# Two attention and FFN layers on one core: row scales of the first FFN's gate and up moved into f32 weights, token scales into Silu and the product

## The chip, the cores and the metric
One core of a Trainium2 chip runs the whole program in one launch. The metric is device time in microseconds (us). Five engines work side by side, each through its own list of instructions, and wait for each other on semaphores: TensorE (PE, matrix products and transposes into PSUM; PEld are its weight loads), VectorE (DVE), ScalarE (ACT), GpSimd (POOL) and SyncE (SP, which issues most of the DMAs).

## What is computed
Four sequences of 256 tokens of width 256 (1024 tokens) pass two layers, each an attention over a context of 64 positions per sequence and an FFN, each with a layer norm ahead and a sum behind:

```python
x = x + _L0_xattn_ref(_layernorm(x), ctx_2048, itok, W_kvc, ...)   # 16 heads, low-rank, rotary
x = x + _L0_ffn_ref(_layernorm(x), w_gate, w_up, w_down, ...)      # fp8-quantised, inner width 704
x = x + _L1_xattn_ref(_layernorm(x), ctx_2048, mask)               # one head
x = x + _L1_ffn_ref(_layernorm(x), gate_w, w_gate, ...)            # 64 experts, 6 per token, and a shared one
```

The change is in the second line. There, tokens and weights are put on an fp8 grid, with a scale per token and per weight row, and the scales are multiplied back:

```python
def _qlinear(qx, scale_x, scale, W, idx, out_idx=None):
    Wr = W[:, idx]
    w_scale = jnp.max(jnp.abs(Wr), axis=1, keepdims=True) / FP8_MAX
    qw = _fp8(Wr / w_scale)
    y = qx * scale_x @ (qw * w_scale).T * scale
qx, sx, sc = _reorder_quantize_x(xf, up_reorder_index)
g = _qlinear(qx, sx, sc, w_gate, ...)
u = _qlinear(qx, sx, sc, w_up, ...)
t = jax.nn.silu(g) * u
qt, st, sct = _reorder_quantize_x(t, down_reorder_index)
y = _qlinear(qt, st, sct, w_down, down_reorder_index)
```

## The kernel before
The order of the work is written out by hand, engine by engine, with semaphores. A batch is one sequence: 256 tokens, worked on as two tiles t of 128 tokens. Stages follow each other: first attention, fp8 FFN, second attention, expert FFN.

**Weights of the fp8 FFN.** During the first attention POOL, ACT and DVE put the three weights on the fp8 grid, in bf16 (`grid_q` counts them; `mag` is their work buffer). Row scales go to memory and come back spread over all partitions as `fg_row`, `fu_row`, `fd_row` (`row_in`). In the last batch of the first attention PE turns the weights (`turn_ffn_weights`, L657) and ACT copies gate and up out of PSUM to `fgT`, `fuT` in bf16, multiplied by `cnt_u` (`turned_weights`, L1077), and down to `fdT` (`turned_down`).

**Tokens.** DVE `token_range` finds the token scales (`scale_of`), ACT `token_scaled` and DVE `token_grid` round the tokens, PE `turn_tokens` turns them, ACT `turned_tokens` copies them to `qT`, in bf16.

**A batch of the FFN.** PE `inner(b)` (L736) forms gate and up of both tiles, each pair in three PSUM banks. DVE `gate(b)` (L1447) multiplies both by token scale and row scale on the way out of PSUM, L1452 into `gs` and L1453 into `us`. ACT applies Silu to `gs` (L1135). DVE `forward(b)` (L1505) multiplies `gs` by `us` (L1511), finds the scale of each token (L1513 to L1516), ACT scales (L1140, L1141), DVE rounds to `tb` (L1519, L1522). PE `down(b)` (L781) turns `tb` (L786), ACT copies it (L1145), PE multiplies by `fdT` (L791), DVE scales (L1539) and adds to x (L1543), then `stats`.

**What sets the order.** `inner(b + 1)` runs while DVE still works on batch b, since `us` frees the banks early (`b_us`). DVE does gate(b + 1) between its roundings of batch b and the token range of batch b + 2. The middle batches stand in a loop (`Fori`) on each engine. When the last `us` is out (`b_us`), PE turns the first tokens of the second attention (`context_turn`, L756) and forms scores (L765); ACT copies them (`context_turned`, L1167) ahead of the last batch's `forward`.

Of the kernel before, what the change touches and what calls it, by code (L numbers as in the profile page):

```python
# [13 lines left out]
ALU = mybir.AluOpType  # L14
# [87 lines left out]
def mega_kernel(nc, x_d, ctx_d, seg_d, msk_d, wkvc_d, wdq_d, wuq_d, wqr_d, wuk_d, wkr_d, wuv_d, wo_d,  # L102
# [7 lines left out]
    with ExitStack() as ctx:  # L110
# [39 lines left out]
        slot5 = sb("slot5", [P, 2 * KD * I1 // 2 + J1 * D // 2 + 2 * I1 + 2 * D])  # L150
# [8 lines left out]
        fgT = part(slot5, 0, I1).bitcast(BF16).rearrange("p (k i) -> p k i", k=KD)  # L159
        fuT = part(slot5, I1, I1).bitcast(BF16).rearrange("p (k i) -> p k i", k=KD)  # L160
        fdT = part(slot5, 2 * I1, J1 * D // 2, C1).bitcast(BF16).rearrange("p (j n) -> p j n", j=J1)
        at5 = 2 * I1 + J1 * D // 2
        fg_row = part(slot5, at5, I1)
        fu_row = part(slot5, at5 + I1, I1)
        fd_row = part(slot5, at5 + 2 * I1, D)
        up_used = part(slot5, at5 + 2 * I1 + D, D)
# [3 lines left out]
        mag = sb("mag", [P, J1 * D])  # L170
        at4 = B * SK // P * D + I1 + KD * I1
# [76 lines left out]
        qT = take_raw(KD * S // 2).bitcast(BF16).rearrange("p (k t) -> p k t", k=KD)  # L248
# [6 lines left out]
        def scale_of(b):  # L255

            return sx[:, TB:2 * TB] if isinstance(b, int) and b == 0 else sx[:, 0:TB]
# [71 lines left out]
        FFN_EV = 2 * KD + J1  # L329
# [3 lines left out]
        def _(sp):  # L333
# [23 lines left out]
            for name in ("a_PTp", "a_op", "a_x", "b_gs", "b_us", "b_qTp", "b_t", "b_tTp", "b_tb",  # L357
                         "b_yp", "d_acc", "d_kept", "d_posp", "d_shTp", "d_shd", "e_add", "e_h", "e_mid",
                         "e_yw"):
                sp.sem_inc(on(name), 1)  # L360
# [6 lines left out]
            for m, row in enumerate((fg_row, fu_row, fd_row)):  # L367
# [147 lines left out]
        def _(pe):  # L515
# [141 lines left out]
            def turn_ffn_weights():  # L657
# [10 lines left out]
                pe.wait_ge(on("wT_ev"), KD)  # L668
# [16 lines left out]
            def attend(b, ahead):  # L685
# [24 lines left out]
                if not ahead and stop >= "B":  # L710
                    pe.wait_ge(on("wT_ev"), 2 * KD)
                    turn_tokens(0, 2)
# [19 lines left out]
            if stop >= "B":  # L732

                cuts = [(0, 512), (512, I1), (I1, 1024), (1024, 2 * I1)]

                def inner(b):  # L736

                    for t in range(TB):
                        pe.wait_ge(on("b_qT"), b * TB + (t + 1))
                        if not (isinstance(b, int) and b == 0):  # L740
                            pe.wait_ge(on("b_us"), b * TB + ((t + 1 - TB) + 1))
                        for lo, hi in cuts:
                            w, at_w = (fgT, lo) if lo < I1 else (fuT, lo - I1)
                            for k in range(KD):
                                ins = mm(PS[:, 1536 * t + lo:1536 * t + hi], qT[:, k, t * P:(t + 1) * P],  # L745
                                         w[:, k, at_w:at_w + hi - lo], start=(k == 0), stop=(k == KD - 1))
# [34 lines left out]
                def down(b, beside=False):  # L781
                    for t in range(TB):
# [4 lines left out]
                        ins.then_inc(on("b_tTp"), 1)  # L787
                    for t in range(TB):
# [4 lines left out]
                    if beside:  # L793
                        context_turn(2)
                        context_read(0)
                    pe.wait_ge(on("b_x"), b * TB + TB)


                pe.wait_ge(on("wT_ev"), FFN_EV)
# [4 lines left out]
                inner(1)  # L804
                with pe.Fori(0, B - 2) as b:
                    down(b)
                    turn_tokens(b + 2, 6)
                    inner(b + 2)
                down(B - 2)
# [12 lines left out]
                down(B - 1, stop >= "C")  # L822
# [151 lines left out]
        def _(act):  # L974
# [73 lines left out]
            def attend(b, ahead):  # L1048
# [6 lines left out]
                else:  # L1055
                    for kk in range(KD):
# [639 lines left out]
```

## Time and profile before
| | us |
|---|---|
| median of 3 runs | 423.22 |
| lowest and highest | 420.73, 426.98 |
| the profiled execution | 421.84 |
| its span, first to last instruction | 419.9 |
| busy in it: PE, DVE, ACT, POOL | 341.3, 283.9, 194.0, 109.0 |
| mean granted TensorE clock | 0.881 |

Busy times are sums over stages with different limits, so they don't tell what sets the time in one of them. The first attention reaches to about 170 us, the fp8 FFN from there to about 245 us, the second attention to about 262 us, and the expert FFN to the end. A granted clock of 1.00 is TensorE's level of 2.4 GHz, 0.50 that of 1.2 GHz; a value between them is a stretch in which it changed.

### The profile page before, as it was taken

The page shows a single profiled execution, that of the slowest core. Times are in us where ns is not written, and L with a number is a line of the kernel's source. Part 1 is how long each engine was busy: PE and PEld are TensorE (multiplying, and loading weights), DVE is VectorE, ACT ScalarE, POOL GpSimd, SP SyncE. Part 2 cuts the span into 40 slices and gives each one's busy share as a digit, 9 for nine tenths or more (in the row PEclk, how much of TensorE's full clock was granted, in tenths as well). Part 3 has the DMA queues.
Part 4 walks back from the last instruction along what each step waited for, and adds up shares of the span by engine and source line. Part 5 has one row for each costly group of instructions (what it writes and reads, how often), then busy time and mean ns, then how long its engine had stood idle before and what let it go on. Part 6 is the DMA issues. An engine that isn't in the chain of part 4 may idle for free.

```text
span 419.9 us, 6816 instructions
## 1 busy us (share of the span) xinstructions
PE 341.3 (81%) x2408; PEld 235.5 (56%) x2411; DVE 283.9 (68%) x651; ACT 194.0 (46%) x450; POOL 109.0 (26%) x159
## 2 busy tenths in 40 slices
PE   4688978997889957654446796999989999998696
PEld 2564545775758745332224674677655666554364
DVE  1499996978988574899999975677753444433233
ACT  2464488769657296263643631344422223322120
POOL 2357705959380000000000101322241111110000
PEclk9998999899999998855665555699999999999989
DMA  8997001200000000599970052000016999999943
GB/s 186 300 263 177 19 1 3 81 0 0 1 0 0 2 0 0 175 281 255 253 183 0 2 176 55 26 27 27 0 52 211 298 303 284 259 255 261 274 92 101
DMA packets 43426, 51.21 MB, mean 122 GB/s; under 512 B 6278, under 2 KB 40998, under 8 KB 43174
## 3 DMA queue, kind: packets, MB, share of 16 engines
q1 hardware_dynamic: 41782, 47.17, 43.8%
q0 software_dynamic: 1616, 3.68, 3.5%
q8 instruction: 17, 0.28, 0.3%
q14 instruction: 11, 0.09, 0.1%
HBM read 48.73 MB, written 2.10 MB: 121 GB/s over the span
## 4 chain that ended last, share of the span: by engine, by line
PE 50%; DVE 29%; ACT 9%; issue 7%; DMA 3%; SPq 1%; DVEq 0%; ACTq 0%
PE PS L919 11%; PE PS L941 5%; PE PS L846 5%; ACT arena L1039 4%; PE PS L654 3%; PE PS L692 3%; PE PS L698 3%; DMA x<-in_x 2%; PE PS L959 2%; PE PS L963 2%; PE PS L870 2%; PE PS L778 2%; DVE arena L1513 2%; DVE arena L1519 2%; DVE cnt_d L1307 2%
## 5 line engine op out<-in xcount | busy, mean ns | idle before, releaser
L919 PE MATMUL PS<-arena 128*128 128x256 bf16 x432 | 53.5, 276 | 0.0
L919 PEld LDWEIGHTS PS<-arena 128*128 128x128 bf16 x432 | 42.7, 99 | 5.4 <-issue 0.4
L480 POOL TENSOR_TENSOR rstd<-ve,cst 128x2 f32 x12 | 8.7, 735 | 132.8 <-DVE ve L1257 132.8
L1039 ACT ACTIVATE arena<-PS,arena 128x64 f32<-128x64 f32 x128 | 27.4, 369 | 19.8 <-DVE arena L1385 19.8
L1652 DVE TENSOR_SCALAR arena<-PS,wslot 128x256 f32<-128x256 f32 x16 | 7.7, 484 | 40.0 <-PE PS L963 40.0
L509 POOL DMA_INDIRECT arena<-xn_scratch,toki x17 | 16.7, 982 | 59.1 <-PE PS L929 51.7
L654 PE MATMUL PS<-arena 128*128 (+1 forms) x128 | 30.4, 397 | 0.3 <-ACT arena L1046 0.3
L654 PEld LDWEIGHTS PS<-arena 128*128 128x128 f32 x128 | 25.1, 199 | 4.2 <-issue 0.6
L1229 ACT CAST arena<-arena 128x256 bf16<-128x256 f32 x16 | 6.5, 404 | 42.0 <-DVE arena L1652 42.0
L981 ACT COPY arena<-PS 128x512 f32<-128x512 f32 (+3 forms) x33 | 17.5, 556 | 13.3 <-PE PS L563 5.2
L846 PE MATMUL PS<-arena,xT 128*128 128x352 f32 x64 | 22.5, 507 | 0.9 <-issue 0.9
L941 PE MATMUL PS<-arena 128*32 128x352 f32 x192 | 17.2, 476 | 5.9 <-issue 5.4
L698 PEld LDWEIGHTS PS<-arena 128*128 128x128 f32 x128 | 16.8, 191 | 5.8 <-issue 5.3
L641 PE MATMUL PS<-arena 96*128 96x256 f32 x64 | 17.1, 421 | 1.9 <-ACT arena L1024 1.9
L745 PE MATMUL PS<-slot,raw 128*128 128x192 bf16 (+3 forms) x61 | 14.9, 419 | 4.5 <-DVE x L1408 3.0
L786 PE MATMUL PS<-identb,arena 128*88 128x128 bf16 x64 | 7.3, 281 | 13.2 <-DVE arena L1522 13.2
L692 PE MATMUL PS<-arena 96*128 (+1 forms) x32 | 16.8, 605 | 1.4 <-ACT arena L981 1.0
L846 PEld LDWEIGHTS PS<-arena,xT 128*128 128x128 f32 x64 | 13.0, 210 | 7.9 <-issue 3.0
L1384 DVE TENSOR_REDUCE arena<-PS 128x16 f32<-128x1024 f32 x8 | 9.8, 1225 | 11.3 <-PE PS L698 11.3
L698 PE MATMUL PS<-arena 128*128 (+1 forms) x128 | 16.8, 274 | 0.0
L615 PE MATMUL PS<-arena 64*64 64x256 f32 x128 | 15.3, 382 | 1.4 <-ACT arena L981 1.4
L641 PEld LDWEIGHTS PS<-arena 96*128 96x128 f32 x64 | 12.8, 208 | 6.2 <-ACT arena L1024 3.2
(271 smaller groups left out, 810.7 us busy)
## 6 DMA issues: line engine op xcount, KB each, us to landing
arena<-in_L_ffn_w_gate SPq DMA_DIRECT2D x12, 704.0 KB, 11.3
arena<-in_L_ffn_w_up SPq DMA_DIRECT2D x12, 704.0 KB, 13.0
arena<-in_L_ffn_w_down SPq DMA_DIRECT2D x12, 448.0 KB, 12.1
arena<-in_L_ffn_w_down SPq DMA_DIRECT2D x24, 128.0 KB, 10.8
slot<-in_L_ffn_w_gate SPq DMA_DIRECT2D x4, 704.0 KB, 11.6
slot<-in_L_ffn_w_up SPq DMA_DIRECT2D x4, 704.0 KB, 13.3
arena<-in_L_xattn_W_o SPq DMA_DIRECT2D x1, 2048.0 KB, 17.2
slot<-in_L_ffn_w_down SPq DMA_DIRECT2D x4, 448.0 KB, 11.9
```

Source lines behind the costliest of these rows:

```text
L509: po.indirect_dma_start(xs[:, g % RING, :], None, xn_d, bass.IndirectOffsetOnAxis(ap=toki[:, g % NG:g % NG + 1], axis=0)).then_inc(on(f"xs ...
L615: ins = mm(o[h, i2 * D:(i2 + 1) * D], kvc[h, b * SK:(b + 1) * SK], M[h, 2 * r2 + i2, :], start=True, stop=True)
L641: ins = mm(bank(k)[:, i * S:(i + 1) * S], wqr[:, 2 * k + i, 1, :], qcT, start=True, stop=True)
L654: ins = mm(bank(5 + 2 * t)[:, 0:D], PT[:, t, r, :], G[:, ds(b, 1), r, :].squeeze(1), start=(r == 0), stop=(r == 7))
L692: mm(o, qcT[:, t * P:(t + 1) * P], U[:, ds(b, 1), h8 * 512:(h8 + 1) * 512].squeeze(1), start=True, stop=False, skip_group_check=True)
L698: ins = mm(o[:, i * P:(i + 1) * P], qcs[:, 4 * h8 + i, t * P:(t + 1) * P], KR[:, ds(b, 1), :].squeeze(1), start=False, stop=(i == 3), skip ...
L745: ins = mm(PS[:, 1536 * t + lo:1536 * t + hi], qT[:, k, t * P:(t + 1) * P], w[:, k, at_w:at_w + hi - lo], start=(k == 0), stop=(k == KD - 1))
L846: ins = mm(o[:, 0:IS], xT[:, k, t * P:(t + 1) * P], sgu[:, a, k, :], start=(k == 0), stop=(k == KD - 1))
L919: ins = mm(PS[:, n * D:(n + 1) * D], DT[:, u, n * P:(n + 1) * P], ysp[:, u, q, :], start=False, stop=False, skip_group_check=True)
L941: ins = mm(bank(5)[j * CAP:(j + 1) * CAP, 0:2 * IE].rearrange("p (a i) -> p a i", a=2), bT[:, u, k, j * CAP:(j + 1) * CAP], ring_gu[slot][ ...
L981: cp(out, in_).then_inc(on("w_ev"), 1)
L1039: ins = fn(sc[:, t, h, :], s[:, h, :], ACT.Exp, bias=nmax[:, t, h:h + 1])
```

## The change
Gate and up weights are multiplied by their row scales when they are evicted from PSUM, and stay in f32, twice as large; the turned tokens `qT` become f32 too, so `inner` is an f32 product. The eviction moves from ACT to DVE, as a product with two factors, and PE's waits for it move from `wT_ev` to `b_w`. `fg_row` and `fu_row` now lie in `mag`, so SP waits for the third weight grid before it loads them.

In the FFN, Silu reads PSUM and takes the token scale as its own scale; the product reads up from PSUM and multiplies by the token scale and by Silu's result, into `gs`. DVE's `gate` is gone. The banks come free with the product (`b_t`), no longer with `us`. PE's `inner` is cut in pieces, and the transposes of the batch before stand between gate and up of the second tile. All loops of this stage are written out.

```diff
-        fgT = part(slot5, 0, I1).bitcast(BF16).rearrange("p (k i) -> p k i", k=KD)
+        fgT = part(slot5, 0, KD * I1).rearrange("p (k i) -> p k i", k=KD)
...
+        fg_row = part(mag, 0, I1)
+        fu_row = part(mag, I1, I1)
...
-        qT = take_raw(KD * S // 2).bitcast(BF16).rearrange("p (k t) -> p k t", k=KD)
+        qT = part(mag, 2 * I1, KD * S).rearrange("p (k t) -> p k t", k=KD)
...
+            for m, row in ((2, fd_row), (0, fg_row), (1, fu_row)):
+                if m == 0:
+                    sp.wait_ge(on("grid_q"), 3)
...
+                def inner(b, t, cuts):
+
+                    if cuts is not up_cuts:
                         pe.wait_ge(on("b_qT"), b * TB + (t + 1))
...
+                        if b:
+                            pe.wait_ge(on("b_t"), (b - 1) * TB + (t + 2))
...
-                inner(0)
+                for t in range(TB):
+                    inner(0, t, gate_cuts + up_cuts)
                 turn_tokens(1, 6)
...
+                for b in range(B - 1):
+                    inner(b + 1, 0, gate_cuts + up_cuts)
+                    inner(b + 1, 1, gate_cuts)
+                    down_turn(b)
+                    inner(b + 1, 1, up_cuts)
+                    down_out(b)
+                    pe.wait_ge(on("b_x"), b * TB + TB)
+                    if b < B - 2:
+                        turn_tokens(b + 2, 6)
                 if stop >= "C":
                     pe.wait_ge(on("late_in"), 96)
-                    pe.wait_ge(on("b_us"), 1 + B * TB)
+                    pe.wait_ge(on("b_t"), 1 + B * TB)
...
                 def gate(b, t):
-                    act.wait_ge(on("b_gs"), b * TB + (t + 2))
-                    fn(gs[:, t], gs[:, t], ACT.Silu).then_inc(on("b_sg"), 1)
+                    act.wait_ge(on("b_gup"), b * TB + (t + 1))
+                    act.wait_ge(on("b_tb"), max(b * TB + (t + 1 - TB), 0) + 1)
+                    fn(gs[:, t], PS[:, 1536 * t:1536 * t + I1], ACT.Silu, scale=scale_of(b)[:, t:t + 1]).then_inc(on("b_sg"), 1)
...
+            def turned_weights(m, out, row):
+
+                v.wait_ge(on("row_in"), 48)
+                for kk in range(KD):
+                    v.wait_ge(on("wT_mm"), m * KD + kk + 1)
+                    stt(out[:, kk, :], bank(m * KD + kk).bitcast(BF16)[:, 0:I1], cnt_u[:, kk:kk + 1], row[:, :],
+                        ALU.mult, ALU.mult).then_inc(on("b_w"), 1)
...
-                        v.wait_ge(on("b_us"), b * TB + (t + 2))
-                        tt(gs[:, t], gs[:, t], us[:, t], ALU.mult).then_inc(on("b_t"), 1)
+                        stt(gs[:, t], PS[:, 1536 * t + I1:1536 * t + 2 * I1], scale_of(b)[:, t:t + 1], gs[:, t],
+                            ALU.mult, ALU.mult).then_inc(on("b_t"), 1)
```

PE's list, one middle batch of the FFN (before, from the loop: L786 and L791 are the transposes and the product of down, L682 the turned tokens, L745 gate and up):

```order
L786 MATMUL PS<-identb,arena 88x128 x8
L783 REGISTER_ALU
L786 MATMUL PS<-identb,arena 88x128 x8
L789 REGISTER_ALU
L791 MATMUL PS<-slot,arena 128x256 x16
L679 ISA
L682 MATMUL PS<-identb,raw 128x128 x2
L679 REGISTER_ALU
L682 MATMUL PS<-identb,raw 128x128 x2
L745 MATMUL PS<-slot,raw 128x512 x2
L745 MATMUL PS<-slot,raw 128x192 x2
L745 MATMUL PS<-slot,raw 128x320 x2
```

The same place in the changed kernel, where L746 is gate and up, L788 and L795 the transposes and the product of down:

```order
L682 MATMUL PS<-identb,raw 128x128 x4
L746 MATMUL PS<-slot,mag 128x512 x2
L746 MATMUL PS<-slot,mag 128x192 x2
L746 MATMUL PS<-slot,mag 128x320 x2
L746 MATMUL PS<-slot,mag 128x384 x2
L746 MATMUL PS<-slot,mag 128x512 x2
L746 MATMUL PS<-slot,mag 128x192 x2
L788 MATMUL PS<-identb,arena 88x128 x16
L746 MATMUL PS<-slot,mag 128x320 x2
L746 MATMUL PS<-slot,mag 128x384 x2
L795 MATMUL PS<-slot,arena 128x256 x16
```

Gate and up of the next batch now stand ahead of the transposes and the product of down of this batch, not behind them in the loop's turn.

ACT's list of the changed kernel, from the end of the third batch into the last (L1138 is Silu, L1150 copies the turned `tb`, L1173 copies the second attention's turned tokens, L1143 and L1144 scale for the rounding):

```order
L1138 ACTIVATE arena<-PS,arena 128x704 [waits b_tb,b_gup]
L1150 COPY arena<-PS 88x1024 [waits b_yp,b_tTp] x2
L1138 ACTIVATE arena<-PS,arena 128x704 [waits b_tb,b_gup]
L1173 COPY raw<-PS 128x512 [waits c_xTp] x2
L1143 ACTIVATE arena<-arena 128x704 [waits b_tq]
L1144 ACTIVATE arena<-arena 128x704
L1143 ACTIVATE arena<-arena 128x704 [waits b_tq]
L1144 ACTIVATE arena<-arena 128x704
L1150 COPY arena<-PS 88x1024 [waits b_yp,b_tTp] x2
```

The two copies stand where they stood, ahead of the last batch's scalings; what moved is PE's transposes that they wait for, from `b_us` to the last `b_t`.

DVE's list of the changed kernel in the last batch of the first attention (L1398 and L1408 belong to the softmax, L1389 is the eviction of the turned weights, L1365 begins the token range):

```order
L1398 TENSOR_REDUCE arena<-PS 128x16
L1399 TENSOR_SCALAR arena<-arena 128x16
L1389 SCALAR_TENSOR_TENSOR slot<-PS,cnt_u,mag 128x704 x2
L1408 TENSOR_REDUCE arena<-arena 128x16
L1409 RECIPROCAL arena<-arena 128x16
L1410 TENSOR_TENSOR arena<-arena 128x1024
L1408 TENSOR_REDUCE arena<-arena 128x16
L1409 RECIPROCAL arena<-arena 128x16
L1410 TENSOR_TENSOR arena<-arena 128x1024
L1389 SCALAR_TENSOR_TENSOR slot<-PS,cnt_u,mag 128x704 x2
L1365 SCALAR_TENSOR_TENSOR raw<-x,mv,slot 128x256 x2
```

The two pairs of L1389 are new in this list; without them the order is that of before.

## Rows read from the trace of the kernel before

**Rows 1.** The page, TensorE's granted clock in 40 slices of 10.5 us.
```profile
PEclk9998999899999998855665555699999999999989
```

**Rows 2.** One batch of the FFN by engine: busy us, instructions, granted clock, DMA.
```profile
175.70:194.70 19.00, 7.33 (x44) 4.68 (x42) 17.86 (x43) 8.93 (x13) 0.72 (x1) 0.62 1.04 261
```

**Rows 3.** Chain of waits, 140 to 275 us: start, us, engine, tile, line.
```profile
175.73 0.89 DVE arena L1511
...
194.70 0.90 DVE arena L1511
...
213.76 0.81 DVE arena L1511
...
230.71 0.90 DVE arena L1511
...
239.01 1.08 PE PS L786 x8
```

**Rows 4.** Groups by line, 176 to 214 us: count | busy us, mean ns.
```profile
L1135 ACT ACTIVATE arena<-arena 128x704 f32<-128x704 f32 x5 | 3.9, 789 | 1.6 <-DVE arena L1452 1.5
...
L1453 DVE SCALAR_TENSOR_TENSOR arena<-PS,arena,slot 128x704 f32<-128x704 f32 x4 | 3.8, 940 | 0.0
```

**Rows 5.** Timeline, DVE: start, us, instructions; a token grid, the adds to x.
```profile
193.23 0.76 DVE L1372 SCALAR_TENSOR_TENSOR raw<-raw 128x256 f32<-128x256 f32 x2
...
228.56 0.76 DVE L1543 TENSOR_TENSOR x<-x,arena 128x256 f32<-128x256 f32 x2
```

**Rows 6.** Timeline, PE, in the expert FFN: L846 and the instruction behind it.
```profile
277.18 4.98 PE L846 MATMUL PS<-arena,xT 128*128 128x352 f32 x16
281.99 0.60 PE L626 MATMUL PS<-cst,xnb 128*128 128x128 f32 x4
```

**Rows 7.** Timeline, PE: gate and up of batches 0, 1, 2 and 3.
```profile
170.04 3.93 PE L745 MATMUL PS<-slot,raw 128*128 128x512 bf16 x15 [3.01 <-DVE x L1408]
...
174.54 2.77 PE L745 MATMUL PS<-slot,raw 128*128 128x512 bf16 x16 [0.35 <-ACT raw L1130]
...
195.76 4.47 PE L745 MATMUL PS<-slot,raw 128*128 128x512 bf16 x15 [0.53 <-ACT raw L1130]
...
214.74 3.77 PE L745 MATMUL PS<-slot,raw 128*128 128x512 bf16 x15 [0.53 <-ACT raw L1130]
```

**Rows 8.** Timeline, PE: transposes of one half of t at full clock.
```profile
201.19 0.64 PE L786 MATMUL PS<-identb,arena 128*88 128x128 bf16 x8 [0.95 <-DVE arena L1522]
```

**Rows 9.** Stretches of 1 us: length, PE busy (records), granted clock, DMA.
```profile
173.00:174.00 1.00, 1.00 (x11) 0.86 0.93 327
...
180.00:181.00 1.00, 0.00 (x0) 0.55 1.12 248
...
200.00:201.00 1.00, 0.24 (x1) 0.71 1.12 225
...
217.00:218.00 1.00, 1.00 (x6) 0.68 0.39 123
```

**Rows 10.** Timeline, end of the first attention: third weight grid, evictions, token range, table load.
```profile
119.90 3.70 POOL L475 TENSOR_TENSOR arena<-slot,mag 128x352 bf16<-128x352 f32 x4
...
147.23 1.70 ACT L1079 ACTIVATE slot<-PS,cnt_u 128x704 bf16<-128x704 bf16 x2
...
154.91 0.87 DVE L1359 SCALAR_TENSOR_TENSOR raw<-x,mv,slot 128x256 f32<-128x256 f32 x2
...
158.28 1.28 ACT L1153 ACT_TABLE_LOAD   x1
```

**Rows 11.** The line L368 that loads the row scales, from issue to landing.
```profile
DMA to landing us min/median/max: 3.4/3.7/4.0
```

**Rows 12.** Timeline, entry to the last batch: second attention's turn, its copy, scaling.
```profile
229.38 1.97 PE L756 MATMUL PS<-cst,mag 128*128 128x128 f32 x8 [2.92 <-DVE x L1543]
...
231.38 0.58 ACT L1167 COPY raw<-PS 128x512 f32<-128x512 f32 x1 [0.27 <-PE PS L756]
...
233.14 0.88 ACT L1140 ACTIVATE arena<-arena 128x704 f32<-128x704 f32 x1 [1.17 <-DVE arena L1516]
```

More of the change, by code:

```diff
@@ L255, in scale_of @@
         def scale_of(b):
[L257 removed]
+            return sx[:, b % 2 * TB:(b % 2 + 1) * TB]
         st = take(8)
@@ L732, in _ @@
             if stop >= "B":
-                cuts = [(0, 512), (512, I1), (I1, 1024), (1024, 2 * I1)]
-                def inner(b):
-                    for t in range(TB):
+                gate_cuts = [(0, 512), (512, I1)]
+                up_cuts = [(I1, 1024), (1024, 2 * I1)]
+                def inner(b, t, cuts):
+                    if cuts is not up_cuts:
                         pe.wait_ge(on("b_qT"), b * TB + (t + 1))
[L740 to L746, printed above, removed]
+                        if b:
+                            pe.wait_ge(on("b_t"), (b - 1) * TB + (t + 2))
+                    for lo, hi in cuts:
+                        w, at_w = (fgT, lo) if lo < I1 else (fuT, lo - I1)
+                        for k in range(KD):
+                            ins = mm(PS[:, 1536 * t + lo:1536 * t + hi], qT[:, k, t * P:(t + 1) * P],
+                                     w[:, k, at_w:at_w + hi - lo], start=(k == 0), stop=(k == KD - 1))
+                    if cuts is not gate_cuts:
                         ins.then_inc(on("b_gup"), 1)
@@ L821, in _ @@
                     ins.then_inc(on("gw_mm"), 1)
-                down(B - 1, stop >= "C")
+                down_turn(B - 1)
+                down_out(B - 1)
+                if stop >= "C":
+                    context_turn(2)
+                    context_read(0)
+                pe.wait_ge(on("b_x"), NT)
                 if stop >= "C":
@@ L1074, in attend @@
                     swap(b + 1, 3)
-            def turned_weights(m, out, kk):
-                act.wait_ge(on("wT_mm"), m * KD + kk + 1)
-                fn(out[:, kk, :], bank(m * KD + kk).bitcast(BF16)[:, 0:I1], ACT.Copy, scale=cnt_u[:, kk:kk + 1]).then_inc(on("wT_ev"), 1)
             def turned_down(first, last):
@@ L1141, in forward @@
                         fn(us[:, t], gs[:, t], ACT.Copy, scale=t_inv[:, t:t + 1]).then_inc(on("b_tm"), 1)
+                    if ahead:
+                        gate(b + 1, 0)
                     for t in range(TB):
@@ L1145, in forward @@
                         cp(tT[:, t].rearrange("p j q -> p (j q)"), bank(6 + t).bitcast(BF16)[0:C1, :]).then_inc(on("b_tT"), 1)
-                        if ahead:
-                            gate(b + 1, t)
                     if ahead > 1:
                         token_scaled(b + 2)
+                    if ahead:
+                        gate(b + 1, 1)
+                    if ahead > 1:
                         turned_tokens(b + 2, 6)
@@ L1158, in _ @@
                         turned_tokens(0, 2)
-                turned_tokens(1, 6)
                 for t in range(TB):
                     gate(0, t)
-                with act.Fori(0, B - 2) as b:
+                turned_tokens(1, 6)
+                for b in range(B - 2):
                     forward(b, 2)
@@ L1388, in attend @@
                         normalise(b + 1, 0, "a_xn")
+                if not ahead:
+                    turned_weights(0, fgT, fg_row)
                 for t in range(TB):
@@ L1445, in _ @@
             if stop >= "B":
-                v.wait_ge(on("row_in"), 48)
-                def gate(b):
-                    for t in range(TB):
-                        v.wait_ge(on("b_gup"), b * TB + (t + 1))
-                        if not (isinstance(b, int) and b == 0):
-                            v.wait_ge(on("b_tb"), b * TB + ((t + 1 - TB) + 1))
-                        stt(gs[:, t], PS[:, 1536 * t:1536 * t + I1], scale_of(b)[:, t:t + 1], fg_row[:, :], ALU.mult, ALU.mult).then_inc(on("b_gs"), 1)
-                        stt(us[:, t], PS[:, 1536 * t + I1:1536 * t + 2 * I1], scale_of(b)[:, t:t + 1], fu_row[:, :], ALU.mult, ALU.mult
-                            ).then_inc(on("b_us"), 1)
                 def context_mask():
@@ L1522, in forward @@
                         stt(tb[:, t], tmag[:, t], SUB, gs[:, t], ALU.max, ALU.subtract, reverse1=True).then_inc(on("b_tb"), 1)
-                    if ahead:
-                        gate(b + 1)
                     if ahead > 1:
@@ L1548, in forward @@
                         token_grid(b + 2)
-                gate(0)
-                with v.Fori(0, B - 2) as b:
-                    ch.enter(b, 6 + TB + 5 + 1 + 3 + 1)
+                for b in range(B - 2):
                     forward(b, 2)
-                ch.leave(B - 2)
                 forward(B - 2, 1)
```

44 lines of the change are left out of this document (14 added, 30 removed).

## The prediction
> **What bounds the kernel now.** I read the page's clock line first [rows 1]: TensorE (PE) runs at full clock almost everywhere, and near half only in slices 17 to 25, about 168 to 262 us: the fp8 FFN and the second attention. The whole change lies there or in the 25 us ahead of it. The table by stretches then says who sets the pace in the FFN: in one batch of 19.00 us VectorE (DVE) is busy 17.86 us, PE 7.33, ScalarE (ACT) 8.93 [rows 2]. The chain of waits agrees [rows 3]: the product of gate and up (L1511) opens each batch, at 175.73, 194.70, 213.76 (I use 213.7) and 230.71 us, and from there on nearly every step is DVE's until PE takes over at 239.01. So the batches take 18.97, 19.0 and 17.0 us, DVE is full, and PE waits for it. I count from these four moments, P0 to P3, of the profiled execution: its time is 421.84 us, and the median of the runs, 423.22, lies 1.4 above it. A measurement can tell about 2% here.
>
> **What DVE is freed of.** Per 128 tokens the two multiplications by token scale and row scale go (L1452, L1453), 0.94 us each [rows 4]. They follow each other by some 0.86 us (on the chain of waits the second counts 0.86), so a batch loses 4 x 0.86 = 3.44 us of DVE work. The product becomes a scaled product that reads PSUM: not in the trace, bounded by 0.90 (the product now [rows 3]) and 0.94 (L1453); I take 0.94. Silu reads PSUM instead of SBUF; now 0.79 us [rows 4]; I take 0.85, between 0.79 and 0.94. Loops become straight code: there, the adds to x begin at 228.56, take 0.76, and the next product follows 1.39 us after their end; a token grid between adds 1.47 (193.23 to 194.70) [rows 3, 5], together 2.9, and I use that. If DVE stayed the bound, a batch would take 19.0 - 3.4 = 15.5 us.
>
> **What PE is given.** The gate and up products become f32. For 128 tokens they stream 2 x 1408 = 2816 columns through weights of 128x128. L846, in the last FFN, is the same case by chance: f32, eight products of 352 columns, 2816 in all. At full clock (2.4 GHz) its 16 records run from 277.18 until PE's next instruction at 281.99 us: 4.81 us [rows 6]. So a batch's gate and up take 9.62 us at full clock and twice that at half; the bf16 ones of a whole batch take 2.8 to 4.5 us now, the longer ones partly at half clock [rows 7].
>
> PE's new order within a batch, counted from P: gate and up of the next batch's tokens 0, 4.81; gate of its tokens 1, 2.40; transposes of this batch's t, 1.1 (0.64 for each half, overlapping [rows 8]); up of tokens 1, 2.40; down product, 16 times 256 columns of bf16 at 2.4 GHz, 1.7, I take 1.8. Sum 12.5 us. It starts 1.05 after P, as now (195.76 - 194.70 [rows 3, 7]), since the transposed tokens come only then.
>
> **The clock.** PE's clock falls when it idles: its work ends at 177.3 us, and from about 180.1 the clock is half. It comes back late: work from 170.04, full at about 173.28; from 195.76, full at about 200.58; from 214.74, full at about 217.64 [rows 7, 9]. That is 3.2, 4.8 and 2.9 us at half, mean 3.65, so each cold start loses 1.83 us. In the new order PE idles from the end of the down product until the next tokens come, some 5 us with four small transposes in between, so I charge cold starts to gate and up of batches 0, 2 and 3 (batch 1 follows batch 0 after 1.3 us).
>
> The Trainium skill, "TensorE: Matmul & The Clock Gate", Part 1, says that for modelling the ramp penalty is under 1% of a typical span. By my rows three ramps are 5.5 us, 1.3%; by the page's sentence the sum below would be smaller by those 5.5 us.
>
> **The sum, step by step.**
> - End of the first attention. Evicting the turned weights moves from ACT (pairs of 1.70 us [rows 10]) to DVE (pairs of 1.8). The first pair delays DVE's softmax sums by 1.8 us; after the second the token range starts at 157.0 instead of 154.91 and is ready at 159.2. But ACT is later than that: its table load starts at 158.28 and its token scaling at 159.81 [rows 10]. ACT loses the evictions but now waits for PE's turned probabilities, and comes to the table load at about 158.4. Cost **0.1**, hidden by ACT's chain; without this cover it would be 2.1. The row scales wait for the third weight grid, which POOL ends at 123.6 us [rows 10], and land in some 3.7 us [rows 11], long before DVE wants them at 147.9: nothing.
> - Batch 0. Its gate and up start at 170.15: tokens 0 are done 4.81 + 1.83 later, 176.8; tokens 1 at 181.6; Silu, so their product at 182.45; 2.3 us on (reduction and scales) the rounding starts, at 184.75. Now the second product is at 178.05 and the rounding at 180.35: **+4.4**.
> - P1. ACT turns the next tokens after Silu, PE restarts at 182.9 and takes 12.5, to 195.4; then scaling and adds 1.3, then 2.9: P1 = 199.6, now 194.70: **+0.5**, 4.9 in all. The rounding is ready at 188.4, before PE asks for it.
> - P2. 1.05 + 1.83 + 12.5 + 1.3 + 2.9 = 19.6 against 19.0: **+0.6**. What DVE saves it spends waiting: it comes to the down product's result at P + 10.4 and gets the second half at P + 15.4.
> - P3. 1.05 + 1.83 + 12.5 + 1.3 + 1.4 = 18.1 against 17.0: **+1.1**.
> - Last batch. PE's turn of the second attention's tokens (L756) waits, now, until the last up is out of PSUM, and runs before P3: at 229.38, with its ACT copies over at 231.96 [rows 12]. Afterwards it waits for the last product, P3 + 3.25, since that frees the banks. ACT's queue has the two copies ahead of the last batch's roundings. Copies are over 2.58 us after L756's start, so at P3 + 5.9; now ACT starts these roundings at P3 + 2.43 (233.14 [rows 12]). Tokens 0 go from 5.9 to 7.6, tokens 1 to 9.2, DVE ends at P3 + 11.2 instead of 8.24: **+2.95**, and the chain behind (PE at 239.01 now [rows 3]) starts that much later.
>
> Sum 0.1 + 4.4 + 0.5 + 0.6 + 1.1 + 2.95 = 9.65, of which 0.1 is in the 170.15 already: **9.6 us**, so 431.4 against 421.84, or 432.8 above the median. I forecast **432.0 us**, between the two. I see nothing behind that takes the delay up: the chain goes on from there through PE, ACT and DVE.
>
> **Rivals.**
> - *The clock does not fall between batches, or is back at once.* Then 3 x 1.83 = 5.5 us go: 421.84 + 4.1 = 425.9, on the median 427.3. For it: PE works on through more of each batch than now. Against: idle stretches of 3 us cost the clock already [rows 7, 9]. It is what the page's sentence comes to. Chance 0.22.
> - *DVE stays the bound and the change pays.* PE's block and its 1.05 us would have to fit before DVE asks for the down product at P + 10.4: gate and up of a batch in at most about 6.5 us rather than 9.62. Then three batches save 3.44 each, batch 0 starts 1.2 late and the last batch's queue costs 2.95: 421.84 - 10.3 + 4.2 = 415.7. Against it stands L846, with the same columns and type. Chance 0.06.
> - *The clock stays at half through the FFN,* as for most of slices 17 to 25 now. Then PE needs 18.8 for gate and up, 2.2 and 3.6 for the rest, 24.6 us a batch: P1 comes 25 late, P2 36, P3 47, and the time is about 472 us. For it: half clock there today although PE is busy half the time. Against: in slice 26, where L846 starts, the clock is full again [rows 1]. Chance 0.07.
> - *The edit moves nothing:* PE's longer block takes just what DVE gives back, and ACT's copies come in time, about 422. That needs the first two rivals halfway. Chance 0.05.
>
> **How the numbers follow.** My case has 0.60. Its own range is 428.5 to 436: cold starts of 2.9 to 4.8 us (1.5 either way on three), PSUM reads (0.5), the last batch's queue 0.5 either way, and 1.4 for the median. The range that leaves out no more than 2 in 10 reaches down over the first rival: 424.5 to 437. Slower by over 2% (above 431.7) is some four fifths of my case and the half clock, 0.55; within 2% the rest of it, the clock that does not fall and no effect, 0.41; faster by over 2% (below 414.8) 0.04.
>
> **What would show it.** Right: DVE idle for 4 to 5 us a batch just ahead of its scaling of the down product, ended by PE; gate and up at about 4.8 us for 128 tokens once the clock is full; the first rounding 4.4 us later; batches of 19 to 20 us although DVE has less to do; ACT's last roundings right behind its two copies. Wrong: batches of 15.5 us with DVE full (the second rival), records of double length through the whole FFN (the third), full clock at each batch's start (the first), or roundings of the last batch that start before the copies.

## The result, and the profile after

| | before | changed |
|---|---|---|
| median of 4 runs, us | 421.98 | 432.53 |
| lowest and highest | 419.08, 426.98 | 431.14, 435.72 |
| profiled execution, its span | 421.84, 419.9 | 435.72, 433.8 |
| mean granted clock | 0.881 | 0.913 |

The ratio of the changed kernel's time to the one before is 1.027 (1.023 to 1.032): slower by 10.55 us in the medians. The profiled execution of the changed kernel is the longest of its four; a second profile of each kernel stands in the first table of the experiments. Medians are of all runs of a kernel, but ratios and comparisons leave out runs more than 1.5% above the fastest of their kernel, among them the profiled ones of bf16, filler and two parts, so of these three profiles only the stretches up to the last rounding of the FFN (Q below) are used.

Four lines from the page of the changed kernel: busy time by engine, the granted clock in 40 slices of 10.8 us, the share of each engine in the chain that ended last, and the group of gate and up.

```profile
PE 365.1 (84%) x2475; PEld 252.8 (58%) x2475; DVE 274.4 (63%) x639; ACT 191.5 (44%) x446; POOL 109.3 (25%) x159
PEclk9998999999989969996969555799999999996989
PE 61%; DVE 21%; ACT 7%; issue 6%; DMA 2%; SPq 1%; DVEq 0%; ACTq 0%
L746 PE MATMUL PS<-slot,mag 128*128 128x512 f32 (+3 forms) x128 | 43.9, 501 | 4.8 <-DVE x L1424 2.7
```

DVE lost 9.5 us of work in all (283.9 before) and PE got 23.8 more, with 43.9 us in gate and up (L746); 61% of the chain that ended last is PE's. This comes although its clock stands higher than before: where [rows 1] has a row of fives and sixes from slice 17 on (slices counted from 0), there are now single sixes between nines, and fives only from slice 22 (239 us), in the last batch and the second attention. The kernel is slower with a faster clock, so the clock is not the cause by itself. A table by engine as in [rows 2], for one later batch, from its first reduction to that of the next: length, busy time of PE, PEld, DVE, ACT and POOL, granted clock, DMA. First the kernel before, then the changed one.

```profile
195.62:214.59 18.97, 9.63 (x51) 5.33 (x52) 17.83 (x41) 9.19 (x15) 0.72 (x1) 0.59 1.10 262
```

```profile
200.77:220.42 19.65, 15.02 (x68) 9.38 (x68) 14.43 (x37) 9.05 (x14) 0.69 (x1) 0.85 1.10 241
```

PE is busy for 15.0 us instead of 9.6 and DVE for 14.4 instead of 17.8. The chain of waits, which in [rows 3] is DVE's from batch to batch, now goes through PE (start, us, engine, tile, line):

```profile
172.28 9.72 PE PS L746 x32
...
200.88 9.31 PE PS L746 x24
210.20 0.89 PE PS L788 x16
211.09 2.42 PE PS L746 x8
...
220.53 9.72 PE PS L746 x24
...
238.12 0.86 DVE arena L1515
...
244.04 0.88 ACT arena L1143
245.73 0.91 DVE arena L1524
```

In a batch, gate of both tiles and up of the first (24 records), the transposes (L788), the last up (8 records) and the product of down follow each other without a gap. DVE waits for their end. Its timeline at the scaling of the product of down, in the three batches; the bracket holds the idle time ahead and what ended it:

```profile
194.85 0.48 DVE L1542 SCALAR_TENSOR_TENSOR arena<-PS,arena,slot 128x256 f32<-128x256 f32 x1 [3.78 <-PE PS L795]
...
214.50 0.48 DVE L1542 SCALAR_TENSOR_TENSOR arena<-PS,arena,slot 128x256 f32<-128x256 f32 x1 [4.19 <-PE PS L795]
...
234.49 0.48 DVE L1542 SCALAR_TENSOR_TENSOR arena<-PS,arena,slot 128x256 f32<-128x256 f32 x1 [4.31 <-PE PS L795]
```

The 3.4 us per batch that DVE no longer works (14.43 against 17.83) it now waits, and a little more.

### The profile page after: what moved, and what is told of

Read it like the earlier page. It is cut to its first block, busy times and chain, and to the rows that moved or that the text cites. A ratio compares the mean times of both kernels' runs of the same rounds, so it can differ in the third digit from the quotient of the medians.

```text
span 433.8 us, 6820 instructions
## 1 busy us (share of the span) xinstructions
PE 365.1 (84%) x2475; PEld 252.8 (58%) x2475; DVE 274.4 (63%) x639; ACT 191.5 (44%) x446; POOL 109.3 (25%) x159
## 4 chain that ended last, share of the span: by engine, by line
PE 61%; DVE 21%; ACT 7%; issue 6%; DMA 2%; SPq 1%; DVEq 0%; ACTq 0%
PE PS L929 11%; PE PS L746 10%; PE PS L951 5%; PE PS L856 4%; PE PS L692 3%; PE PS L698 3%; PE PS L880 3%; ACT arena L1049 2%; DMA slot<-L_ffn_down_reorder_index 2%; PE PS L969 2%; PE PS L973 2%; DVE arena L1356 2%; PE PS L795 2%; PE PS L780 2%; PE PS L654 2%
## 5 line engine op out<-in xcount | busy, mean ns | idle before, releaser
L929 PE MATMUL PS<-arena 128*128 128x256 bf16 x432 | 55.3, 281 | 0.0
L746 PE MATMUL PS<-slot,mag 128*128 128x512 f32 (+3 forms) x128 | 43.9, 501 | 4.8 <-DVE x L1424 2.7
L929 PEld LDWEIGHTS PS<-arena 128*128 128x128 bf16 x432 | 43.7, 101 | 6.2 <-issue 0.4
L746 PEld LDWEIGHTS PS<-slot,mag 128*128 128x128 f32 x128 | 25.2, 207 | 21.4 <-issue 13.0
L654 PE MATMUL PS<-arena 128*128 (+1 forms) x128 | 29.4, 388 | 0.3 <-ACT arena L1056 0.3
L856 PE MATMUL PS<-arena,xT 128*128 128x352 f32 x64 | 21.2, 484 | 0.9 <-issue 0.9
L1398 DVE TENSOR_REDUCE arena<-PS 128x16 f32<-128x1024 f32 x8 | 9.8, 1224 | 11.3 <-PE PS L698 11.3
L698 PE MATMUL PS<-arena 128*128 (+1 forms) x128 | 16.8, 274 | 0.0
## 6 DMA issues: line engine op xcount, KB each, us to landing
slot<-in_L_ffn_w_gate SPq DMA_DIRECT2D x4, 704.0 KB, 11.4
```

Source lines behind the costliest of these rows:

```text
L654: ins = mm(bank(5 + 2 * t)[:, 0:D], PT[:, t, r, :], G[:, ds(b, 1), r, :].squeeze(1), start=(r == 0), stop=(r == 7))
L698: ins = mm(o[:, i * P:(i + 1) * P], qcs[:, 4 * h8 + i, t * P:(t + 1) * P], KR[:, ds(b, 1), :].squeeze(1), start=False, stop=(i == 3), skip ...
L856: ins = mm(o[:, 0:IS], xT[:, k, t * P:(t + 1) * P], sgu[:, a, k, :], start=(k == 0), stop=(k == KD - 1))
L929: ins = mm(PS[:, n * D:(n + 1) * D], DT[:, u, n * P:(n + 1) * P], ysp[:, u, q, :], start=False, stop=False, skip_group_check=True)
```

## Experiments

All times are cut at the same marks. S is the start of the second softmax maximum of the last attention batch, just ahead of the first eviction that moved to DVE; R0 to R3 are the first reductions of the four batches; Q is the last rounding product of the FFN; E0 is the first evacuation of the expert FFN. Five more kernels beside the two were run. The table gives one profile of each of them, and two of the kernels before and changed (us):

| kernel | start to S | S to R0 | R0 to R1 | R1 to R2 | R2 to R3 | R3 to Q | Q to E0 | E0 to end |
|---|---|---|---|---|---|---|---|---|
| before | 146.5 | 30.11 | 18.97 | 18.97 | 17.05 | 5.50 | 76.5 | 106.2 |
| before, again | 147.7 | 30.20 | 18.97 | 18.96 | 17.04 | 5.49 | 75.4 | 107.2 |
| changed | 148.5 | 30.66 | 21.62 | 19.65 | 18.59 | 8.46 | 75.2 | 111.2 |
| changed, again | 147.1 | 30.66 | 21.62 | 19.64 | 18.58 | 8.46 | 75.2 | 108.7 |
| f32 alone | 146.5 | 37.81 | 18.96 | 22.12 | 19.41 | 5.49 | 75.4 | 106.7 |
| bf16 | 147.4 | 27.71 | 18.23 | 18.24 | 15.99 | 8.46 | 74.0 | 111.6 |
| filler | 148.1 | 32.36 | 21.62 | 19.36 | 16.20 | 8.46 | 76.4 | 108.6 |
| banks | 150.9 | 30.66 | 21.62 | 19.78 | 18.66 | 5.54 | 76.8 | 107.5 |
| two parts | 147.0 | 31.59 | 16.19 | 16.16 | 14.68 | 5.53 | 75.7 | 114.7 |

### The same two kernels again

No edit. The first pair of profiles differs by 13.9 us of span, the medians by 10.55; what of that does not come back is not the change.

> The changed kernel once more, for its profile and its times beside the experiments. Theory: the FFN's steps repeat within 1 us (batches of 19 to 20 us, the last batch's roundings 3 us behind their scales), and the ratio to the kernel before is 1.02 to 1.03. In its first profile the experts' stage ended 4.9 us later than its start explains, and the program was 1.95 us late before the change is reached. Theory: both are the run's own (transfers), and this profile has them otherwise. Rival: they belong to the change, and come again at the same size.

> The kernel before once more, for a second profile of its experts' stage. Theory: the groups of experts that wait for weights, and how long, differ between profiles of the same kernel by several us. Rival: they repeat within 1 us, and the changed kernel's later end there is its own.

Measured: the changed kernel 432.6 us, ratio 1.024 (1.010 to 1.039), span of its profile 429.9; the kernel before 422.83 us in one run, span 420.9. From S to Q the two profiles of a kernel agree within 0.1 us in every column, and the changed kernel is later by 8.38 us in the first pair and 8.30 in the second (sums of five columns). Outside of S to Q the pairs do not agree: ahead of S the changed kernel is 1.95 later, then 0.58 earlier; behind E0, in code that the change does not touch, it is 4.9 later, then 1.5. So 8.3 us is what the change does to the FFN; the other 2 us or so of the 10.55 lie in stages that vary. The expert FFN of both kernels, in the first pair of profiles (before, then changed):

```profile
313.66:419.90 106.24, 97.05 (x992) 59.60 (x991) 41.71 (x100) 27.18 (x80) 12.48 (x13) 0.98 0.90 232
```

```profile
322.63:433.80 111.17, 100.11 (x992) 61.30 (x991) 41.79 (x100) 27.39 (x80) 12.44 (x13) 0.95 0.90 222
```

The same 992 products; 1.9 us more idle time of PE (11.06 against 9.19), and 3.1 us more work at a lower clock (0.95 against 0.98), with transfers at 222 GB/s against 232. Whether the changed kernel arrives there in a worse position towards its transfers, or the two profiles merely differ, is not settled. The kernel before repeats here within 1 us (106.2 and 107.2), as the rival on record for its second profile had it, and not with the several us that were expected; the changed kernel's two differ by 2.5. "Banks" and "f32 alone" arrive as late and need 107.5 and 106.7.

### f32 alone: is it the type or the order?

The kernel before, with the f32 weights and tokens in their new places, and nothing else of the change: the old order of PE's work, both scalings on DVE.

```diff
-        fgT = part(slot5, 0, I1).bitcast(BF16).rearrange("p (k i) -> p k i", k=KD)
+        fgT = part(slot5, 0, KD * I1).rearrange("p (k i) -> p k i", k=KD)
...
-        qT = take_raw(KD * S // 2).bitcast(BF16).rearrange("p (k t) -> p k t", k=KD)
+        qT = part(mag, 2 * I1, KD * S).rearrange("p (k t) -> p k t", k=KD)
```

> The kernel before with one part of the change: gate and up weights and turned tokens in f32 (and their places in memory), the row and token scales still applied by DVE, the order and loops of before. Theory (f32 length is the price, and this order hides less of it): the first product 7.6 us later, the later batches 0 to 3 us longer each, 432 to 437. Rival (f32 products hide under DVE, since PE is idle for most of a batch): 421 to 424.

Measured: 435.42 us, ratio 1.034 (1.024 to 1.045), as expected. Its gate and up on PE's timeline, one row for the 32 records of each batch:

```profile
170.26 11.40 PE L747 MATMUL PS<-slot,mag 128*128 128x512 f32 x32 [2.71 <-DVE x L1410]
...
182.23 9.73 PE L747 MATMUL PS<-slot,mag 128*128 128x512 f32 x32 [0.35 <-ACT mag L1132]
...
203.04 12.33 PE L747 MATMUL PS<-slot,mag 128*128 128x512 f32 x32
...
225.16 11.52 PE L747 MATMUL PS<-slot,mag 128*128 128x512 f32 x32
```

9.7 us where the clock is full, 11.4 to 12.3 with a cold start, against 2.8 to 4.5 before [rows 7]. Batch 0, with nothing beside it, pays all of this (S to R0 is 7.7 longer). The batch that computes its next products at full clock (R0 to R1) pays nothing; the two with a cold start pay 3.2 and 2.4, and DVE waits there for PE (2.92 us for L747, ahead of its multiplication at 215.40). Of this wait 2.6 us are the clock (12.33 against 9.73); the rest goes with the start, which for the batch without a loss lies 2.1 us ahead of its R0, and for the next only 0.25 ahead of R1. So the f32 type is the price, and the clock decides for the most part whether the old order can hide it. The rest of the change (the new order and the scales inside Silu and product) takes 4.8 us off this between S and Q (103.8 here, 98.98 in the changed kernel). In the times the two kernels are not told apart (ratios 1.034 and 1.027, with overlapping intervals).

### bf16: the change without its f32

The changed kernel, with weights and tokens back in bf16. This rounds the scaled weights, which the reference does not do, so it is a probe and no replacement.

```diff
-        fgT = part(slot5, 0, KD * I1).rearrange("p (k i) -> p k i", k=KD)
+        fgT = part(slot5, 0, KD * I1 // 2).bitcast(BF16).rearrange("p (k i) -> p k i", k=KD)
...
-        qT = part(mag, 2 * I1, KD * S).rearrange("p (k t) -> p k t", k=KD)
+        qT = part(mag, 2 * I1, KD * S // 2).bitcast(BF16).rearrange("p (k t) -> p k t", k=KD)
```

> The changed kernel with the scaled weights and the tokens in bf16 (the weights are rounded, which the reference does not do), in the same order and with the same work on DVE and ACT. Theory (f32 products of 9.7 us a batch are what took back DVE's gain): batches of 15.5 to 16 us with DVE full, the last batch still 3 us late, 413 to 418 in all, so faster than the kernel before. Rival (order, moved eviction and queues are what cost): 428 or more.

Measured: 419.96 us, ratio 0.988 (0.968 to 1.009): clearly below the changed kernel, and not resolved from the kernel before. The direction against the changed kernel was right, the length of a batch was not: 18.2, 18.2 and 16.0 us, where a full DVE would give 15.5, and faster than the kernel before is not shown. One batch by engine, and the product of down in PE's timeline:

```profile
193.38:211.62 18.24, 10.43 (x52) 6.16 (x52) 14.43 (x38) 9.22 (x14) 0.69 (x1) 0.59 1.10 238
```

```profile
184.60 3.62 PE L795 MATMUL PS<-slot,arena 88*128 88x256 bf16 x16
...
202.84 3.62 PE L795 MATMUL PS<-slot,arena 88*128 88x256 bf16 x16
```

DVE works 14.43 us of 18.24 here too. PE is granted 0.59 in the mean where the changed kernel had 0.85, and the product of down takes 3.62 us at half clock instead of 1.91. DVE still waits for PE: 1.95 and 1.15 us ahead of its scalings of the two halves of that product (204.86 and 206.50). So with the shorter products the low clock is back.

### Filler: what is a cold start worth?

56 products that nobody reads are put on PE behind the product of down of batches 0 and 1, so that the idle stretch ahead of the next tokens is shorter.

```diff
                     down_out(b)
+                    if b < B - 2:
+                        for _ in range(56):
+                            ins = mm(PS[:, 2944:3072], identb[:, :], onesb[:, :], start=True, stop=True, skip_group_check=True)
+                        ins.then_inc(on("b_fill"), 1)
                     pe.wait_ge(on("b_x"), b * TB + TB)
...
+                        if t == 1 and 0 < b < B - 1:
+                            v.wait_ge(on("b_fill"), b)
```

> The changed kernel with 56 extra bf16 products of 128 columns on PE, in two batches, between the down product and the wait for the next tokens; what they compute is not used. Theory (the clock falls in that gap, and each cold start costs some 1.9 us): the clock stays full there and batches 1 and 2 take 17.7 us rather than 19.65, so 3.5 to 4 us less, about 428.5. Rival (the ramp costs nothing that matters, or PE does not set the pace): within 0.5 us of the changed kernel. If the clock falls all the same, the fillers take longer and nothing is won.

Measured: 430.8 us, ratio 1.019 (1.004 to 1.033). PE's timeline, gate and up behind the two stretches of filler (L814), and for each one stretch of 1 us from its beginning (length, busy time of PE, PEld, DVE, ACT and POOL, granted clock, DMA):

```profile
196.75 3.29 PE L814 MATMUL PS<-onesb,identb 128*128 128x128 bf16 x56
...
202.18 9.03 PE L746 MATMUL PS<-slot,mag 128*128 128x512 f32 x24 [0.67 <-DVE arena L1521]
...
216.11 3.29 PE L814 MATMUL PS<-onesb,identb 128*128 128x128 bf16 x56
...
221.54 7.34 PE L746 MATMUL PS<-slot,mag 128*128 128x512 f32 x24 [0.67 <-DVE arena L1521]
```

```profile
203.00:204.00 1.00, 1.00 (x2) 0.34 (x1) 0.93 (x4) 0.44 (x1) 0.00 (x0) 0.50 1.13 314
...
222.00:223.00 1.00, 1.00 (x4) 0.47 (x3) 0.90 (x5) 0.07 (x1) 0.00 (x0) 1.00 0.00 0
```

The same filler kept the clock once and not the other time. Where it was kept, the 24 records took 7.34 us instead of 9.72, and the batch 16.20 instead of 18.59: a cold start costs 2.4 us of the batch, all of it on the path. Where it was not, the batch took 19.36 instead of 19.65. Another cold start of this run was not asked for: batch 0 opened at half clock and S to R0 grew by 1.7. So the FFN of this profile is shorter by only 1.0 us from S to Q (98.00 against 98.98), and the time is not told apart from the changed kernel's (ratios 1.019 and 1.027, with overlapping intervals). Its other three runs took 432.22, 429.37 and 426.26 us at mean clocks of 0.924, 0.932 and 0.947: the shorter, the higher the clock, as if the clock were kept at more places in some runs than in others. Only one run has a trace, so this is not shown.

### Banks: the second attention's turn

The last of the predicted steps. PE turns the second attention's tokens in banks that Silu has read already, so it waits for the last Silu rather than for the last product.

```diff
-                    pe.wait_ge(on("b_t"), 1 + B * TB)
+                    pe.wait_ge(on("b_sg"), B * TB)
                     for b in range(2):
-                        context_turn(b)
+                        context_turn(b, 3 * b)
+                    pe.wait_ge(on("b_t"), 1 + B * TB)
```

> The changed kernel, but the second attention's first two turns go to banks 0 and 3, which Silu alone has to leave, so they and their two ACT copies come before the last batch's product. Theory (the copies stand ahead of the last roundings in ACT's queue and cost 3 us): 2.7 us less than the changed kernel, about 430; ACT's scaling of the last batch starts 2.4 us after its first product, as before. Rival (something else holds the last batch up): the same time as the changed kernel within 0.5 us.

Measured: 431.99 us, ratio 1.023 (1.011 to 1.034). First the entry to the last batch on ACT's timeline of the changed kernel: the second copy of the turned tokens, and the first scaling for the rounding, right behind it. Then the same place in this kernel (L1174 and L1144).

```profile
243.56 0.59 ACT L1173 COPY raw<-PS 128x512 f32<-128x512 f32 x1 [0.27 <-PE PS L758]
244.04 0.88 ACT L1143 ACTIVATE arena<-arena 128x704 f32<-128x704 f32 x1
```

```profile
239.96 1.07 ACT L1174 COPY raw<-PS 128x512 f32<-128x512 f32 x2 [2.93 <-PE PS L758]
243.08 0.88 ACT L1144 ACTIVATE arena<-arena 128x704 f32<-128x704 f32 x1 [2.04 <-DVE arena L1522]
```

The copies are over before DVE's scale is there, and R3 to Q falls from 8.46 to 5.54 us: back to the 5.50 of before. ACT's first scaling starts 2.5 us behind the last batch's product (240.60), against 2.4 expected. But the time did not fall by the 2.7 us that were expected, and Q to E0 is 1.66 longer. By stretches of 5 us counted from Q, changed kernel first:

```profile
272.47:277.47 5.00, 4.87 (x15) 3.79 (x16) 4.04 (x23) 1.67 (x3) 2.18 (x6) 0.59 0.00 0
277.47:282.47 5.00, 4.88 (x31) 3.41 (x31) 3.23 (x20) 2.28 (x5) 1.70 (x5) 1.00 0.16 54
```

```profile
272.12:277.12 5.00, 4.58 (x13) 3.56 (x14) 4.04 (x22) 1.96 (x3) 1.98 (x5) 0.50 0.00 0
277.12:282.12 5.00, 5.00 (x16) 2.90 (x14) 2.14 (x16) 0.86 (x2) 1.26 (x4) 0.79 0.16 54
```

The clock, low since the FFN in both, comes back in the sixth stretch there and in the seventh here; in the last stretch PE does 16 products instead of 31. That the edit caused this is not shown, since the two profiles of the kernel before, with no edit between them, differ there in the same way. Their seventh stretches, with 76.5 and 75.4 us from Q to E0:

```profile
267.14:272.14 5.00, 4.88 (x22) 3.00 (x21) 2.10 (x17) 1.18 (x3) 1.06 (x3) 0.83 0.16 52
```

```profile
268.35:273.35 5.00, 4.88 (x30) 3.31 (x28) 2.89 (x20) 1.93 (x5) 1.70 (x5) 1.00 0.16 52
```

So the queue's 2.9 us are shown by the marks, and in this profile more than half of them are offset by a later return of the clock. What is left, 1.3 us, the times do not resolve.

### Two parts: two bf16 products in place of one f32 product

If f32 is the price, there may be a cheaper way to keep the weights' digits. Each scaled weight is split into two bf16 numbers, the rounded weight and the rounded rest (POOL does it, by a copy and a subtraction), and two bf16 products add up in PSUM where one f32 product stood. The tokens are held in bf16, as before the change. The banks are those of the last experiment.

```diff
+                    for m, w in enumerate((gate_w, up_w)):
+                        for kk in range(KD):
+                            po.wait_ge(on("b_w"), m * KD + kk + 1)
+                            link(po.tensor_copy(w[:, 0, kk, :], wprod[:, m, kk, :]))
+                            po.tensor_tensor(w[:, 1, kk, :], wprod[:, m, kk, :], w[:, 0, kk, :], ALU.subtract).then_inc(on("b_hl"), 1)
...
                         for k in range(KD):
-                            ins = mm(PS[:, 1536 * t + lo:1536 * t + hi], qT[:, k, t * P:(t + 1) * P],
-                                     w[:, k, at_w:at_w + hi - lo], start=(k == 0), stop=(k == KD - 1))
+                            for h in range(2):
+                                ins = mm(PS[:, 1536 * t + lo:1536 * t + hi], qT[:, k, t * P:(t + 1) * P],
+                                         w[:, h, k, at_w:at_w + hi - lo], start=(k == 0 and h == 0), stop=(k == KD - 1 and h == 1))
```

> The changed kernel with banks 0 and 3 for the early turns, and each scaled weight kept as a high and a low bf16 part (POOL makes them), two bf16 products in place of one f32 product; turned tokens in bf16, which is exact on their grid. Theory: gate and up of a batch take 4.7 us at full clock, PE is done before DVE asks, batches of 15.5 to 16 us with DVE full, 411 to 416, faster than both kernels. Rival (the two parts are too late, or PE at half clock still sets the pace): 420 or more.

Measured: 416.14 us, ratio 0.9885 (0.984 to 0.993) over ten runs: below the kernel before by 1.15%, which is clear of the noise but less than 2%, and below the changed one by 16 us. The time lies just above the 411 to 416 that were expected. From S to Q it takes 84.2 us, against 90.6 before and 98.98 changed. A batch takes 16.2, 16.2 and 14.7 us, with DVE working 14.44 of 16.16:

```profile
194.81:210.97 16.16, 10.37 (x67) 6.63 (x68) 14.44 (x37) 9.29 (x14) 0.69 (x1) 0.82 1.10 254
```

Compare with bf16, which has the same DVE work and half as many products of gate and up: 18.24 us at a clock of 0.59. Twice the products went with a clock of 0.82, and PE was busy as long (10.37 and 10.43 us). Ahead of the FFN the split cost something that was not in any sum here: gate and up start 26.0 us after S (172.99) instead of 23.8, and S to R0 is 0.9 longer than in the changed kernel. DVE's timeline while POOL splits the weights, and POOL's:

```profile
151.63 1.22 DVE L1423 TENSOR_TENSOR arena<-arena 128x1024 f32<-128x1024 f32 x1
154.31 1.85 DVE L1423 TENSOR_TENSOR arena<-arena 128x1024 f32<-128x1024 f32 x1
157.81 2.13 DVE L1378 SCALAR_TENSOR_TENSOR raw<-x,mv,slot 128x256 f32<-128x256 f32 x2
160.69 1.50 DVE L1382 TENSOR_SCALAR arena<-arena 128x2 f32<-128x2 f32 x1
...
166.08 0.88 DVE L1378 SCALAR_TENSOR_TENSOR raw<-x,mv,slot 128x256 f32<-128x256 f32 x2
167.72 0.17 DVE L1382 TENSOR_SCALAR arena<-arena 128x2 f32<-128x2 f32 x1
```

```profile
151.71 1.78 POOL L490 CAST slot<-arena 128x704 bf16<-128x704 f32 x1
153.57 1.52 POOL L491 TENSOR_TENSOR slot<-arena,slot 128x704 bf16<-128x704 f32 x1
...
157.94 1.71 POOL L491 TENSOR_TENSOR slot<-arena,slot 128x704 bf16<-128x704 f32 x1
...
160.64 1.52 POOL L491 TENSOR_TENSOR slot<-arena,slot 128x704 bf16<-128x704 f32 x1
```

## Why the prediction was right or wrong, step by step

The forecast was 432.0 us, in a range of 424.5 to 437.0, with 0.55 on slower by over 2%; 432.53 came. But the agreement within 0.5 us is luck: the FFN's own delay is 8.4 us, not 9.6, and the rest was made up by stages that the sum left out. Differences from the kernel before are taken here less the 1.95 us by which the changed profile was late at S; the moments named are those of the profile.

| step | predicted | measured |
|---|---|---|
| end of the first attention (counted in the next) | 0.1 | 0.3 |
| batch 0, first rounding (185.26 against 180.35) | 4.4 | 2.96 |
| P1, further (R1 3.20 later in all) | 0.5 | 0.24 |
| P2 | 0.6 | 0.68 |
| P3 | 1.1 | 1.54 |
| last batch (R3 to Q) | 2.95 | 2.96 |
| to the last rounding | 9.6 | 8.38 |

- **End of the first attention.** DVE's pairs of evictions took 1.81 and 1.80 us, as priced. Small, but mis-sized: the clock fell there, and PE's turned probabilities, for which ACT waits ahead of its table load, took 1.97 us instead of 1.09. (The last of them took 1.97 us in "f32 alone" too, where these evictions stay on ACT.) The table load came at 160.81, 0.58 later than before instead of 0.1, and gate and up at 172.28, 0.3 later.
- **Batch 0: the cold start failed.** The step said that gate and up "are done 4.81 + 1.83 later". They were done without the 1.83: PE had been idle for 2.71 us and the clock stayed full, in both profiles of the changed kernel and in "banks".

```profile
172.28 9.71 PE L746 MATMUL PS<-slot,mag 128*128 128x512 f32 x32 [2.71 <-DVE x L1424]
```

  9.71 us for both tiles is 4.86 for 128 tokens, against the 4.81 taken from L846 [rows 6]. In "filler" and "f32 alone" the same 32 records took 11.40 us behind an idle stretch of the same 2.71 us, 1.7 more: the price was right, that it has to be paid was not. This is also why the second batch (R1) is later by 3.2 us in all, where P1 was to be later by 4.9.
- **P2 and P3.** The order that was worked out is the one the chain shows, and the cold starts came. P3's was larger than the mean that I charged: 9.72 us against 7.37 for the 24 records of batch 1 at full clock, so 2.35 and not 1.83; in P2 it was 9.31, so 1.94. Together that is 0.6 more than was charged, and the two steps fell short by 0.5.
- **DVE waits for what it was freed of.** Right: 3.78, 4.19 and 4.31 us idle, against 4 to 5, ended by PE, and some 0.3 us more ahead of the second half each time.
- **Last batch.** Right, and shown by "banks": ACT's scaling starts 6.0 us behind the last batch's product (238.03; 5.9 predicted), right behind the second copy, and the 2.96 us vanish when the copies come earlier.
- **"I see nothing behind that takes the delay up."** Not quite: from Q to E0 the changed kernel is 1.4 and 0.2 us shorter than before in the two pairs. The two profiles of the kernel before differ there by 1.1 us without any edit, with a different return of the clock in the second attention, so the shorter time is no measured effect of the change.
- **What the sum left out.** It charged nothing ahead of S and behind E0, and the first pair of profiles differs by 6.9 us there, the second by 0.95. These stages vary by a few us between profiles of one kernel, so 10.55 less 8.3 is no measured cost of the change.
- **Two slips that do not bear on the forecast.** The rival with half clock counts 18.8 us for gate and up, where twice 9.62 is 19.24. And if slices are counted from 0, as for slice 26, slices 17 to 25 are 178 to 273 us, not 168 to 262; slice 17 then begins just ahead of the 180.1 at which [rows 9] has the clock fall.

The rivals. *The clock does not fall between batches:* not between batches, but at batch 0 it came true, for one of the three cold starts. The two that came in the FFN, 1.94 and 2.35 us, are 1.0% of the 433.8 us of span. The Trainium skill, "TensorE: Matmul & The Clock Gate", Part 1, puts the ramp penalty at under 1% of a typical kernel span. This trace is at that edge with the two in the FFN alone. *DVE stays the bound* was out, since gate and up take 9.7 us; what it needs, products of at most 6.5 us, the two-part kernel has in batch 1, with 3.75 and 1.36 us for its two pieces (5.70 and 1.36 in batch 2, behind a cold start), and there batches of 16.2 us came near to the 15.5. *Half clock throughout* did not come with f32, and nearly did with bf16 (0.59). *The edit moves nothing* was out.

## What to carry to other kernels

Scaling a weight ahead of time saves a multiplication on the evicting engine but can change the product's type: count the columns at the new type's rate before counting the saved multiplications, since 3.4 us of DVE per batch were bought here with 5 to 7 us of PE (9.7 against 2.8 to 4.5). Where the other factor is exact in bf16, two bf16 products with the weight split in two gave the saving for about half of that PE time (5.1 us in batch 1, 7.1 behind a cold start). And where PE becomes the bound of a stage with waits, reckon each restart both with and without a cold start: with one a batch was 2.4 us longer here ("filler"), and at batch 0 the idle time ahead did not tell which it would be.

## What was not expected of the hardware

**The same idle time, two clocks.** Gate and up of batch 0 start in the changed kernel and in "filler" behind 2.71 us of idle PE. The first stretch of 1 us in which PE works again, changed kernel and then "filler" (172.28 and 171.88 are the starts):

```profile
172.00:173.00 1.00, 0.72 (x2) 0.49 (x3) 0.91 (x7) 0.00 (x0) 0.00 (x0) 1.00 0.00 0
```

```profile
172.00:173.00 1.00, 1.00 (x2) 0.49 (x3) 0.89 (x7) 0.00 (x0) 0.00 (x0) 0.50 0.06 9
```

One has the full clock and one half of it, and in "filler" the clock was still at 1.00 a stretch earlier: it fell when PE had already begun again. The code up to there is the same in both. No run here tells what decides it.

**POOL's work stretched DVE's.** In the two-part kernel some DVE instructions that ran beside POOL's split took up to almost nine times as long as the same ones at another moment: 1.85 against 1.22 us (L1423), 2.13 against 0.88 (the pair of L1378), 1.50 against 0.17 (L1382). The last is an instruction on two columns, so it can hardly be its own data that it waited for; it started at 160.69 and ended at 162.19, and POOL's subtraction of the same moment ran from 160.64 to 162.16. It goes the other way too: the L1423 that took only 1.22 us ran beside a copy of POOL's (L490, 151.71) that took 1.78 us, where the other three took 0.77, 0.77 and 0.96. That the two engines were held up by one another is read from these times; no run that moves POOL's work away was made.
